# Turning x2 and x3 by VectorE blocks and a trip through memory

**Trace summary.** How to read it: one execution, slowest core, us unless ns; L and a number is a source line. 1 busy time by engine, 2 the same in 40 slices (tenths; PEclk the granted TensorE clock), 3 DMA queues, 4 the chain that set the end, 5 groups by cost and what they waited for, 6 DMA issues and landing times.

```text
span 221.8 us, 5308 instructions; the slowest of 8 cores (220.2 to 221.8 us)
## 1 busy us (share of the span) xinstructions
PE 211.3 (95%) x1638; PEld 205.2 (93%) x1638; DVE 169.7 (77%) x531; ACT 157.7 (71%) x374; POOL 128.3 (58%) x236
## 2 busy tenths in 40 slices
PE   7899999999999999999999999999999999999960
PEld 7799979999998999999999999999999999999940
DVE  0455655798597879597888986889979779987884
ACT  2367947889897389795788827888747779877740
POOL 1111565889999759892748458482375335347063
PEclk9999999999999999999999999999999999999997
DMA  5999364101000000000000000000000100201112
GB/s 134 279 252 239 121 146 89 30 3 49 3 0 0 4 1 3 0 0 3 1 0 4 0 0 4 1 3 0 0 3 1 47 4 0 95 6 47 47 47 95
DMA packets 9406, 9.77 MB, mean 44 GB/s; under 512 B 1442, under 2 KB 8100, under 8 KB 9380
## 3 DMA queue, kind: packets, MB, share of 16 engines
q1 hardware_dynamic: 9092, 9.18, 15.2%
q10 hardware_dynamic: 288, 0.27, 0.6%
HBM read 7.35 MB, written 2.10 MB: 43 GB/s over the span
## 4 chain that ended last, share of the span: by engine, by line
PE 89%; POOL 3%; DMA 2%; issue 2%; DVE 1%; ACT 0%; POOLq 0%
PE bank L587 20%; PE bank L589 20%; PE bank L588 20%; PE bank L602 6%; PE bank L749 3%; PE bank L650 3%; PE bank L595 3%; PE bank L818 3%; PE bank L824 3%; DMA adjT<-in_adjT 2%; PE bank L708 2%; PE bank L767 1%; PE bank L625 1%; PE bank L801 1%; PE bank L734 1%
## 5 line engine op out<-in xcount | busy, mean ns | idle before, releaser
L884 ACT ACTIVATE x<-x,ln_shift,ln_rstd 128x256 f32<-128x256 f32 x48 | 26.1, 595 | 4.2 <-POOL ln_shift L1429 4.2
L1425 POOL TENSOR_TENSOR ln_rstd<-ln_var_eps,neg_half 128x2 f32<-128x2 f32 x31 | 23.7, 764 | 2.6
L1422 POOL TENSOR_SCALAR ln_var_eps<-ln_mean_var 128x2 f32<-128x2 f32 x31 | 7.9, 256 | 22.9 <-DVE ln_mean_var L1097 21.6
L956 ACT ACTIVATE h_act<-bank,hyp_b_col 128x256 f32<-128x256 f32 x32 | 13.3, 469 | 9.4 <-PE bank L589 5.8
L587 PE MATMUL bank<-w_hop_hi,x3T_hi 128*128 128x256 f32 x64 | 19.1, 299 | 0.0
L587 PE MATMUL bank<-w2c_hi,hT_hi 128*128 128x258 f32 x64 | 19.1, 298 | 0.0
L587 PE MATMUL bank<-kxT_hi,hyp_w1T_hi 128*128 128x256 f32 x64 | 18.6, 290 | 0.0
L588 PE MATMUL bank<-w2c_lo,hT_hi 128*128 128x258 f32 x64 | 18.2, 284 | 0.0
L589 PE MATMUL bank<-w2c_hi,hT_lo 128*128 128x258 f32 x64 | 18.1, 283 | 0.0
L589 PE MATMUL bank<-w_hop_hi,x3T_lo 128*128 128x256 f32 x64 | 18.0, 281 | 0.0
L588 PE MATMUL bank<-w_hop_lo,x3T_hi 128*128 128x256 f32 x64 | 18.0, 281 | 0.0
(11 more groups left out here) (191 smaller groups left out, 860.4 us busy)
## 6 DMA issues: line engine op xcount, KB each, us to landing
x_in<-in_x SPq DMA_DIRECT2D x8, 256.0 KB, 5.0
out<-y SPq DMA_DIRECT2D x7, 256.0 KB, 2.2
adjT<-in_adjT SPq DMA_DIRECT2D x8, 128.0 KB, 6.2
qkv<-in_w_hop SPq DMA_DIRECT2D x2, 384.0 KB, 8.6
x<-in_w SPq DMA_DIRECT2D x2, 256.0 KB, 6.8
h_act<-in_hyp_w1T SPq DMA_DIRECT2D x1, 512.0 KB, 7.9
y_pair<-in_hyp_w2T SPq DMA_DIRECT2D x1, 512.0 KB, 9.0
w_qkv_raw<-in_w_qkv SPq DMA_DIRECT2D x1, 384.0 KB, 9.5
```

The costliest lines, as they stand in the source:

```text
L884: nc.scalar.activation(buf[p][:, g, :], buf[p][:, g, :], ACT.Identity, bias=shift[n][p][:, g:g + 1], scale=rstd[n][p][:, g:g + 1]).then_in ...
L956: last = nc.scalar.activation(h_act[p][:, h, :], bank_of(f"widen{half}", p)[:, i * G * N:(i + 1) * G * N], ACT.Relu, bias=hyp_b1_col[:, h: ...
L1422: gp.tensor_scalar(var_eps[n][p][:], mean_var[n][p][:, :, 1], EPS, None, ALU.add).then_inc(averaged[n].sem, 1)
L1425: gp.tensor_tensor(rstd[n][p][:], var_eps[n][p][:], neg_half[:], ALU.pow).then_inc(rooted[n].sem, 1)
```

**Timings so far.**

| of the slowest core | value |
|---|---|
| profiled execution, span | 221.8 us (all cores 220.2 to 221.8) |
| timed runs, median | 223.35 us |
| PE busy | 211.3 us, 95%, 1638 matmuls |
| PEld busy | 205.2 us, 93% |
| DVE (VectorE) busy | 169.7 us, 77%, 531 instructions |
| ACT (ScalarE) busy | 157.7 us, 71% |
| POOL (GpSimd) busy | 128.3 us, 58% |
| chain that ended last | PE 89%, POOL 3%, DMA 2%, issue 2%, DVE 1% |
| granted TensorE clock | 0.993 on this core |
| queue q1 | 9092 packets, 9.18 MB, 15.2% of 16 engines |

**Task.**

```python
x = _layernorm(x + _L0_gnn_ref(x, adj, ...))   # 3 GCN layers: adj @ (x @ W) + b, relu between
x = _layernorm(x + _L1_gnn_ref(x, adj, ...))   # hypergraph convolution 256 -> 512, relu, norm, 512 -> 256
x = _layernorm(x + _L2_gnn_ref(x, adj, ...))   # qk, v = x @ W; w = softmax(sum(q k^T * adj)); w * v
x = _layernorm(x + _L3_gnn_ref(x, adj, ...))   # diffusion: sum over k of (T^k x) @ Wk + bk, relu
```

**Patch.** For pairs 0 to 6 of x2 and 0 to 5 of x3 the four turns on TensorE are dropped. VectorE turns the tile in blocks of 32x32, the sync engine's queue writes the result to memory in one transfer and reads it back in four, so that the blocks come to their place; the halves are then made from that tile instead of a bank. The layout of x2T and x3T changes from feature chunk, graph to graph, feature chunk. The steps of all engines are ordered anew (the new times of all lists differ; a few lines are shown).

```diff
+BLOCK = 32
+X2_BY_DMA = 7
+X3_BY_DMA = 6
...
-    "x2T": (84.02, 98.03, 111.27, 121.44, 143.71, 150.04, 160.39, 179.09),
...
-    "x3T": (121.87, 145.55, 152.46, 167.77, 173.18, 184.78, 193.44, 201.01),
...
+    "x2T": (None, None, None, None, None, None, None, 170.93),
...
+    "x3T": (None, None, None, None, None, None, 187.81, 195.24),
+    "s_y2_0": (128.68, 143.09, 155.79, 169.44, 177.96, 185.50, 191.29, 198.71),
...
+    "x3T_hi": (126.60, 133.38, 150.02, 167.77, 175.36, 183.93, 188.70, 195.92),
...
+    "x3T_lo": (127.41, 134.39, 150.69, 168.51, 176.15, 184.60, 189.55, 196.71),
...
+    "x2_blocks": (79.06, 91.30, 96.79, 115.34, 126.41, 143.35, 152.54, None),
+    "x3_blocks": (118.21, 124.74, 140.17, 156.62, 166.60, 175.54, None, None),
...
-    "store_1": (None, None, None, None, None, None, None, 215.82),
...
+    "store_1": (None, None, None, None, None, None, None, 211.12),
...
+    "x3_write": (118.93, 125.47, 140.89, 158.55, 167.32, 176.26, None, None),
+    "x3_read": (122.26, 128.80, 144.57, 161.88, 170.65, 179.59, None, None),
...
+        x2_blocks, x3_blocks, x2_turned, x3_turned = (
+            ring(n, 1, [P, G, F]) for n in ("x2_blocks", "x3_blocks", "x2_turned", "x3_turned"))
+        x2_dram, x3_dram = (nc.dram_tensor(n, (PAIRS, G * FC, P, N), F32).ap() for n in ("x2_dram", "x3_dram"))
...
+        def x3_in_turn(eng, p):
+
+            after(eng, x3T_ps if p >= X3_BY_DMA else x3_back, p)
+            return bank_of("x3T", p)[:] if p >= X3_BY_DMA else flat(x3_turned[p])
...
+            def write_blocks(blocks, blocked, dram, written, p):
+
+                after(sp, blocked, p)
+                sp.dma_start(dram[p].rearrange("q m n -> m q n"),
+                             flat(blocks[p]).rearrange("m (q n) -> m q n", n=N)).then_inc(written.sem, 16)
+
+            def read_blocks(dram, written, tile, hi, lo, back, p):
+
+                after(sp, written, p)
+                after(sp, hi, tile.before(p))
+                after(sp, lo, tile.before(p))
+                for j in range(P // BLOCK):
+                    own = slice(j * BLOCK, (j + 1) * BLOCK)
+                    sp.dma_start(flat(tile[p])[own, :].rearrange("a (r b) -> a r b", b=BLOCK),
+                                 dram[p][:, :, own].rearrange("q (i a) b -> a (q i) b", a=BLOCK)).then_inc(back.sem, 16)
...
             def x3T_hi_(p):
-                after(act, x3T_ps, p)
+                raw_ = x3_in_turn(act, p)
...
-                copy(flat(x3T[p][0]), bank_of("x3T", p)[:]).then_inc(x3T_hi.sem, 1)
+                copy(flat(x3T[p][0]), raw_).then_inc(x3T_hi.sem, 1)
...
+            def to_blocks(normed_, x_, blocks, written, blocked, p):
+
+                after(dve, normed_, p)
+                after(dve, written, blocks.before(p))
+                v.transpose(flat(blocks[p]), flat(x_[p])).then_inc(blocked.sem, 1)
...
-                trailing(flat(x3T[p][1]), bank_of("x3T", p)[:], flat(x3T[p][0]), x3T_lo)
+                raw_ = bank_of("x3T", p)[:] if p >= X3_BY_DMA else flat(x3_turned[p])
+                trailing(flat(x3T[p][1]), raw_, flat(x3T[p][0]), x3T_lo)
```

More of the change, by code:

```diff
@@ L29 @@
 TINY = 1.1754944e-38
+BLOCK = 32
+X2_BY_DMA = 7
+X3_BY_DMA = 6
 PE_PLAN = {
[7 rows of a table removed]
[L42 to L47, removed]
[4 rows of a table removed]
-    "turn_q": (62.47, 72.81, 87.27, 101.02, 111.05, 125.85, 140.24, 160.17),
[7 rows of a table removed]
-    "score": (106.60, 109.41, 137.74, 145.99, 161.69, 174.32, 178.88, 187.26),
[4 rows of a table removed]
@@ L65 @@
-    "s_row": (131.93, 152.24, 165.44, 175.84, 185.64, 193.88, 197.99, 205.46),
[3 rows of a table removed]
[7 rows of a table added]
+    "deg": (28.13, 39.67, 55.99, 62.12, 93.91, 100.10, 110.30, 130.25),
+    "as2": (15.31, 23.61, 31.06, 37.34, 51.97, 65.05, 77.12, 95.17),
+    "s3": (22.15, 29.60, 38.21, 48.18, 63.18, 75.66, 87.32, 118.34),
+    "gcn": (25.95, 36.61, 43.65, 60.58, 73.47, 86.18, 93.18, 126.88),
+    "setup_w2_sums": 16.19,
+    "setup_wa": 83.27,
[4 rows of a table added]
+    "turn_q": (55.80, 71.83, 82.67, 99.91, 109.93, 123.58, 138.28, 158.02),
[7 rows of a table added]
+    "score": (106.97, 110.11, 126.69, 137.22, 154.14, 165.47, 174.81, 180.73),
[4 rows of a table added]
@@ L69 @@
+    "s_row": (133.71, 146.45, 162.60, 171.70, 180.92, 188.19, 193.59, 200.92),
[3 rows of a table added]
 }
 ACT_PLAN = {
[L71 to L87, removed]
[7 rows of a table removed]
-    "setup_w_qkv": 65.28,
[4 rows of a table removed]
-    "setup_w_s": 102.25,
-    "exp": (109.49, 113.01, 140.02, 148.56, 164.25, 175.21, 181.35, 189.59),
[4 rows of a table removed]
@@ L106 @@
-    "edge": (131.77, 153.76, 166.72, 177.68, 186.19, 194.58, 197.84, 205.25),
-    "y1": (139.53, 156.00, 159.26, 180.85, 189.09, 193.09, 202.15, 208.69),
-    "norm3": (171.21, 184.63, 187.62, 196.01, 202.64, 209.69, 211.66, None),
+    "setup_load_w1": 1.22,
+    "setup_load_vec_cols": 0.73,
+    "setup_w1": 5.20,
+    "ax_hi": (7.73, 12.04, 15.57, 20.50, 30.60, 35.99, 46.92, 52.82),
+    "setup_w2": 8.54,
+    "k": (11.75, 12.54, 26.16, 32.08, 68.14, 83.55, 90.87, 105.27),
+    "h1": (10.14, 16.91, 22.44, 26.45, 37.31, 51.35, 57.31, 71.00),
@@ new lines @@
+    "setup_w3": 16.37,
+    "s2": (14.05, 21.95, 30.11, 34.34, 50.86, 60.38, 75.14, 92.30),
+    "h2": (18.38, 24.69, 32.87, 38.78, 53.32, 66.14, 80.45, 97.15),
+    "adjT_hi": (16.07, 20.04, 29.81, 40.90, 57.00, 75.63, 83.84, 94.31),
+    "s3": (23.91, 32.37, 40.40, 49.83, 64.84, 79.46, 89.39, 119.99),
+    "setup_hyp_w1T": 28.86,
+    "setup_w2_rows": 19.78,
+    "norm0": (31.10, 43.92, 54.79, 70.01, 93.32, 99.51, 112.79, 133.91),
+    "setup_hops": 41.20,
+    "kx_hi": (36.81, 48.38, 65.33, 79.95, 98.62, 109.41, 119.25, 139.83),
[7 rows of a table added]
@@ L109 @@
+    "setup_w_qkv": 62.28,
[4 rows of a table added]
+    "setup_w_s": 97.04,
+    "exp": (107.82, 111.73, 129.28, 138.78, 158.07, 166.72, 176.65, 182.31),
[4 rows of a table added]
+    "edge": (134.90, 145.26, 163.18, 172.02, 180.65, 189.19, 194.54, 200.88),
+    "y1": (136.27, 140.33, 160.93, 177.71, 184.46, 190.57, 198.09, 203.59),
+    "norm3": (156.04, 179.18, 187.71, 191.06, 198.58, 205.86, 207.44, None),
 }
 DVE_PLAN = {
-    "setup_w1": 4.98,
-    "incidence": (4.88, 10.51, 15.65, 16.00, 30.30, 41.29, 77.68, 99.91),
-    "edge_inv": (4.93, 10.56, 16.28, 22.77, 39.01, 52.77, 84.24, 100.31),
@@ L114 @@
[L114 to L122, removed]
@@ L123 @@
-    "setup_vectors": 22.12,
[4 rows of a table removed]
[L128 to L135, removed]
@@ L136 @@
-    "q_red": (64.39, 73.72, 87.69, 102.68, 112.88, 126.27, 140.66, 160.59),
[6 rows of a table removed]
-    "scored": (100.39, 108.76, 133.98, 143.91, 158.10, 173.44, 177.57, 185.94),
-    "max": (107.77, 112.55, 138.19, 147.42, 163.79, 174.75, 179.30, 188.29),
-    "prob_inv": (110.58, 117.67, 141.20, 150.51, 165.33, 177.09, 183.68, 190.67),
-    "setup_w_s_lo": 110.66,
-    "prob": (111.79, 125.84, 141.57, 150.92, 166.19, 178.00, 185.86, 191.14),
[5 rows of a table removed]
-    "sums": (137.63, 158.53, 171.81, 181.57, 190.75, 197.75, 202.89, 209.18),
@@ L154 @@
-    "sums_inv": (140.36, 159.17, 172.45, 182.69, 191.39, 198.93, 203.17, 209.80),
[12 rows of a table removed]
+    "setup_w1": 7.10,
+    "incidence": (5.83, 8.93, 10.30, 16.82, 29.02, 40.62, 66.22, 83.69),
+    "edge_inv": (7.02, 9.61, 12.23, 19.12, 45.18, 54.61, 73.30, 85.74),
+    "ax_lo": (8.15, 12.67, 16.21, 21.13, 31.23, 40.01, 47.55, 53.57),
+    "setup_w2": 9.69,
+    "h1_lo": (11.08, 18.51, 24.05, 29.59, 39.40, 52.96, 63.03, 72.69),
+    "deg_floor": (12.31, 28.94, 32.25, 35.16, 84.93, 85.98, 96.52, 114.53),
+    "deg_rec": (12.51, 32.17, 35.08, 41.19, 85.67, 88.11, 96.72, 123.44),
@@ new lines @@
+    "degree": (21.74, 35.24, 36.87, 61.31, 88.80, 92.56, 109.45, 128.75),
+    "setup_w3": 17.38,
+    "h2_lo": (19.92, 27.47, 34.47, 42.04, 60.70, 70.42, 82.09, 109.60),
+    "kscale": (31.84, 42.65, 58.48, 69.48, 96.19, 100.86, 114.61, 130.88),
+    "setup_vectors": 6.40,
[4 rows of a table added]
+    "setup_w_s": 89.04,
+    "setup_w2c": 35.31,
+    "kx_lo": (38.13, 51.07, 69.81, 80.80, 99.26, 110.92, 120.76, 141.64),
+    "hT_lo0": (48.16, 61.77, 75.28, 92.80, 103.94, 115.95, 130.27, 149.53),
+    "hT_lo1": (48.77, 62.41, 78.08, 93.46, 105.40, 119.21, 132.12, 153.66),
@@ new lines @@
+    "q_add": (51.68, 68.27, 79.67, 97.81, 107.71, 121.37, 136.43, 155.49),
+    "neg_m0": (54.54, 69.40, 81.41, 97.74, 110.21, 123.36, 142.25, 158.22),
+    "neg_m1": (57.86, 71.20, 83.62, 100.11, 112.95, 124.12, 142.46, 159.98),
+    "q_red": (57.94, 73.38, 83.07, 100.31, 111.53, 124.20, 139.27, 158.69),
[6 rows of a table added]
+    "scored": (106.12, 109.00, 125.35, 135.98, 152.09, 164.23, 173.90, 180.07),
+    "max": (107.37, 110.51, 128.41, 138.33, 157.62, 166.26, 175.21, 181.35),
+    "prob_inv": (109.52, 112.87, 130.20, 141.56, 159.24, 167.60, 179.52, 185.21),
@@ L167 @@
+    "setup_w_s_lo": 101.19,
```

(114 more changed lines are left out.)

**Predicted.** The prediction took TensorE to bound the kernel, almost without a gap from 9 to 209 us. Its sum was 223.3 - 5.7 (turns) + 1.5 (slower read), about 219.0 us, between 214.5 and 227.5.

**Outcome.** The kernel now needs 6.0% more time.

The changed kernel takes 236.74 us (median of 4 runs, 236.4 to 237.43), the kernel before 223.36 us in the same series: ratio 1.0599, 95% interval 1.0568 to 1.0629. It is 13.4 us slower, where 219.0 us, 4.3 us less than before, was forecast. The profiled execution spans 235.5 us on its slowest core (all cores 230.8 to 235.5).

What follows compares the result with a forecast made beforehand.

Steps and rivals of the forecast that it cites:

- the lists' own times taken as a forecast: Last store at the kernel's end: the orders' own start times bring it forward by 4.7 us, from 215.82 to 211.12.
- the matmuls stay fed: TensorE around the dropped turns: it waits for nothing there, so all 5.7 us come off if matmuls behind stay fed.
- What came off TensorE: TensorE's chain: thirteen of sixteen groups of four turns go, 0.44 us each, together 5.7 us.
- VectorE's blocks, called off the chain: VectorE: thirteen tiles turned in blocks, about 9 us on top of 169.7 us busy, below TensorE's load, so off the chain.
- The trip: Write and read back of each turned tile: 7.7 us with issue, the read 4.3, can stay hidden behind other matmuls.
- the rival: Read-back: 59 ns per short run, read some 5 us late, TensorE waits at six consumers, some 230 us; slower 0.31.
- a slow read: Read-back of turned tiles: somewhat slower than planned, against thin margins before the low halves of x3; gives back 1.5 us.
- queue traffic is nearly nil from 60 to 200 us: DMA queues between 60 and 200 us: almost no traffic, so the trip can stay hidden.

**Why the prediction was wrong.**

The forecast was 219.0 us, faster; measured were 236.74 us, slower by 6%. Each engine works through one fixed list of steps, and the change put new lists in place of all the old ones.

**Main cause: the new order of the lists.** With all new lists kept and TensorE turning x2 and x3 as before, the kernel took 239.8 us against 223.8, 16.0 us more (14.3 by the two quicker of its four runs), although it then does the same work as the kernel before. With nothing turned for those pairs on any engine it still took 231.5 us. In the changed kernel TensorE has done 618 matmuls after 85 us, the kernel before 662, and neither has turned anything by then; the run in which nothing of those pairs is turned has 618 as well, with the same waits of 2.1, 1.4 and 1.1 us. The traces fit lists that leave steps of VectorE and GpSimd ahead of TensorE's next matmul without margin, so that delays there reach TensorE: its wait of 2.1 us for h_w, where the kernel before waited 0.4 us in all for that step, ends behind a relay of VectorE's q_mean (82.83 us), four short steps of GpSimd (83.08 to 85.08) and VectorE's h_w (85.18). No run moved a single step to test this.

From run to run, each in its median: before 223.8; new order with turns 239.8 (+16.0); turns taken away and nothing in their place 231.5 (-8.3); VectorE's blocks added 236.8 (+5.4); write and read added, which is the changed kernel, 236.7 (-0.1).

**The step that failed: the lists' own times taken as a forecast.** The prediction read 4.7 us off the last store's place in the lists (215.82 to 211.12) and took it that the matmuls stay fed. The lists only set an order; what matters is how late the chip runs against them. In the kernel before, the first turn of x2, listed at 84.02, began at 86.41, 2.4 us late. TensorE's step s_row in the fourth layer, listed at 131.93 for its first pair and at 205.46 for its last, began at 134.8 and 209.16, 2.9 and 3.7 us late. In the changed kernel the first blocks, listed at 79.06, began at 88.19, 9.1 us late, and s_row, listed at 133.71 and 200.92, at 149.9 and 223.16, 16.2 and 22.2 us late. Most of a whole new order could not be checked from one trace, and the prediction charged it nothing; the run with the turns put back priced it at 16.0 us.

**What came off TensorE: held in part.** The prediction took 5.7 us off for thirteen groups of four turns at 0.44 us each. The 52 turns went, but handing them over in the new lists brought 3.0 us, or 1.4 by the quicker runs with the turns put back: the blocks in their place took 5.4 us back.

**VectorE's blocks, called off the chain: wrong.** The prediction let VectorE turn the tiles at no cost, as it was less busy than TensorE. The size of the blocks was right (13 of 708 ns, 9.2 us, where 9 were expected), but not that they cost nothing: with blocks the kernel took 236.8 us, without them and with nothing in their place 231.5, 5.4 us less. VectorE is below TensorE in its mean busy share (78%), yet is busy 111 of the 125 us from 85 to 210 us, and DVE makes up 16% of the chain.

**The trip and the rival: the trip was hidden in the time, and the rival's mechanism did not happen.** The prediction expected a slow read to give back 1.5 us, its strongest rival some 12 us by 59 ns for each run of 128 bytes. The 34,320 packets more on q1 took 591 us of engine time (30.0% of 16 engines over 235.5 us, less 15.2% over 221.8), 17 ns each. Reads landed in 2.5 us in the median, and with write and read left out the kernel took 236.8 us, the same. A slow read did occur: on the slowest core one transfer of the last trip took 5.0 us, and TensorE's waits for x3's low halves came to 3.0 us instead of the 1.7 without the trip; on five of the eight cores they hardly grew (1.7 to 1.9). The time passed the rival's 230 us for another reason. Late reads do their harm in lists without room: with the trip put into the old lists, the kernel took 295.3 us, and ScalarE stood 42.1 us before the high halves of x3. The reading that queue traffic is nearly nil from 60 to 200 us was too generous: in the trace of the kernel before it holds up to about 172 us, and then stores move 47 to 95 GB/s in some stretches of 5.5 us.

**What was not seen: GpSimd holds VectorE up.** A sum of VectorE with both operands in SBUF, the engines' own memory, took 2.38 us instead of 0.65 while GpSimd worked on 128x768 elements for 1.85 us; low halves made with one operand in a PSUM bank stayed at 678 ns. In the kernel before, the same GpSimd operation ran beside passes with at most one operand in SBUF and held none of them up. The change itself added such meetings, as the low halves of x2 and x3 are no longer made from a bank: one of x3 took 1.30 us beside a GpSimd sum, and TensorE stood 1.1 us for it. With the turns put back in the new lists VectorE was busy 176.1 us, with the same instructions 169.7 us before. With GpSimd's second sum for x2 cut to two columns the new lists took 231.9 us (4.8 less), the old ones 222.55 (1.0 less). The Trainium skill, "SBUF — State Buffer", section "SBUF: two separate sides", says that a VectorE operation with two SBUF inputs and a GpSimd operation that reads SBUF take one port pair by an exclusive lock, for the whole instruction. The trace agrees: the sum of 2.38 us, a low half of 1.54 us and one of 1.30 us each end 0.5 to 0.6 us after the GpSimd operation beside them.

**The clock made it a little worse.** On the slowest core the granted clock was 0.50 (1.2 GHz) from 94.5 to 101.3 us, after TensorE had stood for 2.1 us and two waits of 0.8 us since 83.66 us. It was 0.50 again from about 207.5 to 210.5 us, after the wait of 1.8 us. At half the clock the first stretch costs up to 3.4 us. The three cores with the lowest clock there (0.50 to 0.62 in the mean) span 233.1 to 235.5 us, the five others (0.75 to 1.00) 230.8 to 232.1. The kernel before shows no fall until its tail. How much of the order's 16 us is collisions, how much margins and how much the clock stays open.

**What to carry to other kernels.**

When a change replaces the order of every queue, price the order as a change of its own: run the new order with the old method, and the old order with the new method, before judging the method. The times from which a static order is made are no forecast; compare where a step stands in the list with where it starts in the trace, early in the kernel, and see whether the lateness grows. A trip through memory of some 8 us added nothing to the median here in lists that leave it that room, and 59 us or more in lists that do not: look for the room on every in-order queue that waits for it. An engine that is less busy than the bottleneck is not free for that alone: 9.2 us more of VectorE's work cost 5.4 us.

**What was not expected of the hardware.**

- 2,048 runs of 128 bytes for a tile are cheap: 17 ns of a DMA engine for each added packet of the trip, written or read, where the packets of before, 1 KB each in the mean and most of them in the crowded first 60 us, took 59 ns. A tile is written in 2.3 us and each quarter read back in 2.5.
- VectorE turns 128x512 f32 in 32x32 blocks in 708 ns, near a plain pass of 678 ns.
- Moving an operand of a VectorE pass from a PSUM bank to SBUF made it exposed to GpSimd: the low half of x2 went from 678 ns to 802 in the mean, by one pass of 1,539 ns among seven; the six others took 669 to 689 ns.
